# Key rows scaled on ScalarE, norm weights on the queries, reciprocal sums spread by fp32 turns

**Profile.** How to read it: one execution, slowest core, us unless ns; L and a number is a source line. 1 busy time by engine, 2 the same in 40 slices (tenths; PEclk the granted TensorE clock), 3 DMA queues, 4 the chain that set the end, 5 groups by cost and what they waited for, 6 DMA issues and landing times. The chain is left out here.

```text
span 1834.4 us, 28808 instructions
## 1 busy us (share of the span) xinstructions
PE 1597.5 (87%) x10069; PEld 973.7 (53%) x10200; DVE 1222.3 (67%) x2189; ACT 1037.8 (57%) x1842; POOL 1175.7 (64%) x910
## 2 busy tenths in 40 slices
PE   2787899999999988698889999999886899998758
PEld 0375566665666654344545555555433776774323
DVE  7457777877778777492477767677664586657463
ACT  1237667677676766331376667666651385667251
POOL 6536768677676666443588988898752275656361
PEclk9898999999999999999999999999998899999879
DMA  2214455364553446410244444443341165546410
GB/s 115 109 61 104 105 118 135 70 151 91 133 140 75 108 100 138 170 40 1 98 106 129 129 116 88 131 128 90 78 113 60 44 137 129 111 91 136 135 75 24
DMA packets 245615, 188.51 MB, mean 103 GB/s; under 512 B 23472, under 2 KB 237104, under 8 KB 238304
## 3 DMA queue, kind: packets, MB, share of 16 engines
q1 hardware_dynamic: 241104, 148.40, 34.7%
q10 hardware_dynamic: 4368, 38.28, 5.6%
HBM read 76.48 MB, written 1.05 MB: 42 GB/s over the span
## 5 line engine op out<-in xcount | busy, mean ns | idle before, releaser
L919 POOL TENSOR_TENSOR l1x_probs<-l1x_exp,l1x_probs 128x768 bf16<-128x768 f32 x128 | 233.2, 1831 | 85.8 <-ACT l1x_probs L682 85.8
L674 ACT ACTIVATE l1x_exp<-psum,l1x_exp_bias,l1x_q_scale 128x768 f32<-128x768 f32 x128 | 127.1, 993 | 179.2 <-DVE l1x_exp_bias L840 178.8
L31 PE MATMUL psum<-round_weights_hi,context_T_hi 128*128 128x256 bf16 (+1 forms) x640 | 177.2, 277 | 23.7 <-DVE l1x_qT_lo L789 9.1
L919 POOL TENSOR_TENSOR l2x_probs<-l2x_exp,l2x_probs 128x512 bf16<-128x512 f32 x128 | 163.0, 1279 | 37.7 <-ACT l2x_probs L682 37.5
L929 POOL TENSOR_TENSOR round_weights_lo<-round_weights,round_weights_hi 128x1024 bf16<-128x1024 f32 (+1 forms) x60 | 124.1, 2073 | 97.9 <-ACT round_weights_hi L707 97.8
L32 PE MATMUL psum<-round_weights_lo,context_T_hi 128*128 128x256 bf16 (+1 forms) x640 | 177.2, 277 | 0.0
L33 PE MATMUL psum<-round_weights_hi,context_T_lo 128*128 128x256 bf16 (+1 forms) x640 | 177.2, 277 | 0.0
L838 DVE TENSOR_REDUCE l1x_score_max<-psum 128x1 f32<-128x768 f32 x128 | 121.8, 951 | 62.6 <-PE psum L33 62.4
L674 ACT ACTIVATE l2x_exp<-l2x_exp,l2x_exp_bias 128x512 f32<-128x512 f32 x128 | 92.2, 720 | 124.8 <-DVE l2x_exp_bias L834 124.2
L919 POOL TENSOR_TENSOR l3x_probs<-l3x_exp,l3x_probs 128x768 bf16<-128x768 f32 x64 | 116.2, 1819 | 51.7 <-ACT l3x_probs L682 51.6
L862 DVE STREAM_TRANSPOSE l1x_prob_blocks<-l1x_probs 128x768 f32<-128x768 f32 x128 | 124.1, 970 | 21.8 <-POOL l1x_probs L919 21.8
(11 more groups left out here) (393 smaller groups left out, 5028.4 us busy)
## 6 DMA issues: line engine op xcount, KB each, us to landing
l1x_pT<-l1x_prob_blocks SPq DMA_DIRECT2D x512, 96.0 KB, 2.3
l2x_pT<-l2x_prob_blocks SPq DMA_DIRECT2D x512, 64.0 KB, 2.0
l3x_pT<-l3x_prob_blocks SPq DMA_DIRECT2D x256, 96.0 KB, 2.3
round_weights<-l_qkv_dram ACTq DMA_DIRECT2D x12, 1536.0 KB, 6.0
l1x_wo_raw<-l_wo_dram ACTq DMA_DIRECT2D x7, 1024.0 KB, 8.5
l2x_wo_raw<-l_wo_dram ACTq DMA_DIRECT2D x7, 1024.0 KB, 8.5
round_weights<-l_qkv_dram SPq DMA_DIRECT2D x4, 1536.0 KB, 10.5
l3f_w_raw<-l_w_dram SPq DMA_DIRECT2D x6, 1024.0 KB, 11.9
```

The source lines that it names most:

```text
L31: pe.matmul(out, lh, rh, start=first, stop=False)
L674: act.activation(E[:], E[:] if self.rope else c.ps[:, lo:hi], ACT.Exp, bias=self.bias[:, i:i + 1], scale=scale, accum_out=self.sums[:, i:i ...
L919: pool.tensor_tensor(low, self.E[u % 3][:], high, ALU.subtract).then_inc(self.p_lo, 1)
```

**Timings so far.**

- median of 3 runs: 1836.82 us (1836.57 to 1841.39)
- profiled execution: 1836.26 us, its span 1834.4 us
- mean granted clock of TensorE: 0.957 of full speed
- busy: PE: 1597.5 us (87% of the span)
- busy: DVE, ACT, POOL: 1222.3, 1037.8, 1175.7 us (67%, 57%, 64%)

**Task.**

```python
def rms_norm(x, w):
    var = jnp.mean(jnp.square(x), axis=-1, keepdims=True)
    return x * jax.lax.rsqrt(var + EPS) * w
q = rms_norm(q, q_norm_w)              # per head, over its 128 numbers
k = rms_norm(k, k_norm_w)
p = softmax(q @ k.T * scale)           # rows are queries, columns keys
out = (p @ v) @ Wo
```

**Patch.** Three things change, and the code around them stays:

1. In layer 1 the key rows are scaled by ACT (`act_key_rows`, six activations with `k_scale` as their scale) in slot 8, behind `act_block` and ahead of the weights' high parts. DVE's six instructions of slot 7 go. The product of the norm weights is now one number per partition and multiplies the queries: as the scale of L640, and in L789, which becomes a scalar_tensor_tensor.
2. In POOL's function `pool_key_scale` is written ahead of the low part of a probability and one slot later; its place in the queue is what it was.
3. In all three layers the reciprocals are no longer split. Each quad's four columns are spread by four fp32 transposes of a broadcast column in place of eight bf16 matmuls. L852 and L854 go.

```diff
@@ -372,7 +372,7 @@
             "turn_made": self.XN * H, "turn_hi": self.XN * H, "turn_lo": self.XN * H,
-            "scored": U, "max_done": U * (norm or rope), "bias_done": U, "exp_done": U, "recip_done": 3 * Q,
+            "scored": U, "max_done": U * (norm or rope), "bias_done": U, "exp_done": U, "recip_done": Q,
             "recip_made": Q, "recip_saved": Q, "p_hi": U, "p_lo": U, "p_blocks": U,
...
             "p_turned2": 256 * len(range(2, Q, 3)),
@@ -538,14 +538,12 @@
-        self.wait(pe, self.recip_done, 3 * q + 3)
+        self.wait(pe, self.recip_done, q + 1)
         self.wait(pe, self.o_made, q)
...
             i = (4 * q + h) % self.UNITS
-            for part in range(2):
-                last = pe.matmul(self.c.bank(4, P, self.HD, at=h * P),
-                                 self.recip_parts[part][:, i:i + 1].to_broadcast([P, self.HD]), self.c.ident16[:],
-                                 start=part == 0, stop=part == 1)
+            last = pe.transpose(self.c.bank(4, P, self.HD, at=h * P),
+                                self.recip[:, i:i + 1].to_broadcast([P, self.HD]), self.c.ident[:])
         last.then_inc(self.recip_made, 1)
...
     def pe_output(self, pe, q, h, s):
@@ -637,7 +635,9 @@
             cols = slice(t * BANK, (t + 1) * BANK)
-            act.activation(high, made, ACT.Copy)
+            if H == 0 and t == 0:
+                self.wait(act, self.setup_done, 1)
+            act.activation(high, made, ACT.Copy, scale=self.norm_w[:])
             self.wait(act, self.q_steps, 2 * (H - 1) + t + 1)
...
             if t == 0:
@@ -645,6 +645,13 @@
             act.activation(high, made, ACT.Copy, scale=float(HD) ** -0.5).then_inc(self.job_act, 1)
+
+    def act_key_rows(self, act, H):
+
+        self.wait(act, self.k_steps, 2 * H + 2)
+        for i in range(self.KB):
+            last = act.activation(self.key_rows[0][:, i, :], self.k_raw[:, i, :], ACT.Copy, scale=self.k_scale[:, i:i + 1])
+        last.then_inc(self.k_rows, 1)
...
@@ -751,6 +758,9 @@
                     self.act_block(act, H, j)
+            if self.norm:
+                for H in self.half_at(s, 8):
+                    self.act_key_rows(act, H)
             for q in self.quad_at(s, self.PV - 1):
...
             self.act_weights(act, s)
@@ -786,7 +796,7 @@
         if self.norm:
-            dve.tensor_tensor(low, made, high, ALU.subtract).then_inc(self.job_dve, 1)
+            dve.scalar_tensor_tensor(low, made, self.norm_w[:], high, ALU.mult, ALU.subtract).then_inc(self.job_dve, 1)
         else:
...
                .then_inc(self.job_dve, 1)
@@ -796,14 +806,6 @@
         dve.reduce_sum(self.k_sums[:], self.key_rows[0][:], AX.X).then_inc(self.k_sum, 1)
-
-    def dve_key_rows(self, dve, H):
-
-        self.wait(dve, self.k_steps, 2 * H + 2)
-        for i in range(self.KB):
-            last = dve.scalar_tensor_tensor(self.key_rows[0][:, i, :], self.k_raw[:, i, :], self.k_scale[:, i:i + 1],
-                                            self.norm_w[:], ALU.mult, ALU.mult)
-        last.then_inc(self.k_rows, 1)
...
@@ -845,13 +847,8 @@
         cols = slice(4 * q % self.UNITS, 4 * q % self.UNITS + 4)
-        high, low = (w[:, cols] for w in self.recip_parts)
         self.wait(dve, self.exp_done, 4 * (q + 1))
         dve.reciprocal(self.recip[:, cols], self.sums[:, cols]).then_inc(self.recip_done, 1)
-        self.wait(dve, self.recip_done, 3 * q + 1)
-        dve.tensor_copy(high, self.recip[:, cols]).then_inc(self.recip_done, 1)
-        self.wait(dve, self.recip_done, 3 * q + 2)
-        dve.tensor_tensor(low, self.recip[:, cols], high, ALU.subtract).then_inc(self.recip_done, 1)
...
@@ -896,10 +893,6 @@
                     self.dve_key_sums(dve, H)
-                for H in self.half_at(s, 7):
-                    if H == 0:
-                        self.wait(dve, self.setup_done, 1)
-                    self.dve_key_rows(dve, H)
             for q in self.quad_at(s, self.PV + self.pv_last):
...
             for q in self.quad_at(s, self.PV + 9):
@@ -1000,11 +993,12 @@
                 self.pool_output_low(pool, q)
+            if self.norm:
+                for H in self.half_at(s, 7):
+                    self.pool_key_scale(pool, H)
             if 0 <= s - 1 < self.U:
...
             if self.norm:
-                for H in self.half_at(s, 6):
-                    self.pool_key_scale(pool, H)
                 for H in self.half_at(s, 7):
...
                 for H in self.half_at(s, 9):
@@ -1084,7 +1078,6 @@
             self.recip_sb, self.o_sb = c.xn[:, 2, :], c.xn[:, 3, :]
-            self.recip_parts = pair("exp_recip", [P, self.UNITS])
             self.top, self.bias, self.sums, self.recip = (
...
             self.key_rows = [sb(f"key_rows{i}", [P, KB, HD]) for i in range(1 if self.norm else 2)]
@@ -1096,7 +1089,7 @@
                 self.q_scale = [sb(f"q_scale{b}", [P, 2 * GROUP]) for b in range(2)]
-                self.q_norm, self.k_norm, self.norm_w = (sb(n, [P, HD]) for n in ("q_norm_w", "k_norm_w", "norm_w"))
+                self.q_norm, self.k_norm, self.norm_w = (sb(n, [P, 1]) for n in ("q_norm_w", "k_norm_w", "norm_w"))
                 loads = [(self.q_norm, extra["qw"]), (self.k_norm, extra["kw"])]
...
                 self.k_raw, self.k_turn, self.k_cos, self.k_sin = (
@@ -1861,7 +1854,7 @@
     d["l1_wo"] = heads_out(v["L1_xattn_Wo"], 128)
-    d["l1_qw"], d["l1_kw"] = rows(v["L1_xattn_q_norm_w"]), rows(v["L1_xattn_k_norm_w"])
+    d["l1_qw"], d["l1_kw"] = v["L1_xattn_q_norm_w"][:, None], v["L1_xattn_k_norm_w"][:, None]
     d["l2_qkv"] = heads_together(v["L2_xattn_wk"], v["L2_xattn_wv"], v["L2_xattn_wq"], 128)
...
     d.update(rotation_tables(128))
```

**Outcome.** New time over old: 0.9686, so faster.

The changed kernel takes 1780.09 us (median of 4 runs, 1777.94 to 1781.25) against 1836.69 (median of 4, 1835.50 to 1841.39). The ratio is 0.9686, with a 95% interval of 0.9666 to 0.9706: 3.1% faster. The profiled execution has a span of 1779.3 us; 1834.4 - 1779.3 = 55.1 us are to be accounted for.

What follows compares the result with a forecast made beforehand. PE was taken to bound layers 1 and 2, so only its idle stretches or clock matter. Terms 43 - 1.5 + 38 = 79.5, less a fifth 64, gave 1836 - 64 = 1772 us, range 1748 to 1808.

Steps and rivals of the forecast that it cites:

- the six waits and their dips: Layer 1, L500 waiting for DVE's x_state: all six go, 20 us, and clock dips behind them 9.6 us.
- the fifth: Whole sum: a fifth taken off for hidden waits coming back, 79.5 to 64 us; POOL in layer 2 named likeliest.
- The first halves: Layer 1, waits of 6.5 us for key rows and 9.1 us for the query's low part: 9.1 gained, plus 4 in dips.
- of the other 10.1 I take 3.6: First halves outside the third's pair (5.5 us): only 3.6 us goes, since query and key work is simply due at once.
- Key rows late on ACT: Layer 1, slot 8: main term -1.5 us over 16 halves; as a rival, the turn waits 0.4 to 0.8, 1798 us, chance 0.13.
- the slack of +0.2: Slot 8: key rows ready 5.3 us after scores end, PE arrives at 5.5; slack 0.2 us, between +0.7 and -0.4.
- no wait of L500 would exceed 1 us: Sign for layer 1: PE's first turn of the key rows never waits over 1 us.
- The norm weights on the queries: Pointer adds 0.09 us to each of 32 L640, 3 us covered by ACT's idle time; L789 nothing, 0.09 at most.
- The spread: PE, each quad: four fp32 turns 0.44 us against 0.45 for eight spreads, so 0; slower-side rival 1868 us, chance 0.07.
- Layer 3 and the tails: Reciprocal roundings gone: three tails with dips 13 us; layer 3's 5.71 us CAST wait with dip 5.6, three smaller ones 2.
- five such, 8; of the shorter waits ... half: 6: Layer 2, PE's waits at L493 behind DVE's stretched roundings: five of some 1.6 us, 8, and half the rest, 6.
- the layer's tail: Layer 2's last quad: reciprocal roundings of 2.5 us go, with a clock dip of 1.6 behind them.

Runs made afterwards that it cites:

- e2: Changed kernel with the reciprocal roundings and eight bf16 spreads put back, so only key rows move to ACT and norm weights to the queries: 1806.79 us.
- e5: Changed kernel plus six unread two-input instructions (scalar_tensor_tensor, SBUF) on DVE where the key rows were made: 1847.61 us, ratio 1.0060 to the kernel before.
- e9: Changed kernel with the key rows given back to DVE in slot 7, as one-input tensor_scalar between SBUF tiles; norm weights stay on the queries: 1800.25 us.
- e6: Changed kernel plus six unread row maxima of one SBUF input on DVE where the key rows were made: 1778.20 us.
- e4: Changed kernel with ACT's six key rows moved from behind slot 8's query block to ahead of that slot's exp: 1767.11 us.
- e3: Keys-only kernel (roundings still made and waited for) with four fp32 turns in place of the eight bf16 spreads: 1805.54 us.
- e1: Kernel before with the reciprocal part alone: no roundings, four fp32 turns a quad; key rows stay on DVE: 1807.89 us.
- e11: Changed kernel, key rows ahead of exp, layer 2's spread one slot earlier, POOL's output-weight low parts cut to 16 of 512 columns (computation left out): 1757.94 us.

**Why the prediction was right, and where not.**

*Layer 1, the six waits and their dips.* Right. All six waits for `x_state` are gone, and `e2` shows it with this part alone. `e5` and `e9` bring waits back by a stretched form, and `e6`, with as many instructions that aren't stretched, doesn't. The granted clock stood at 1.00 over 300 to 700. The forecast for the stage, with its part of the tails and the fifth taken off, was some 38 us; it gave 38.6. That these two agree is in part luck: without the fifth the terms add up to some 47, and the 9 us that are missing have a cause that the fifth didn't name, ACT's queue (below).

*The first halves.* The step "of the other 10.1 I take 3.6" was right only in that most would stay. The query waits went, 9.1 us, but L500 waits more (3.31 and 4.24 in halves 2 and 3, where it was 1.59 and 2.95), now for the key rows on ACT, and a dip follows as before. The reason that I gave, work simply due at once, was wrong for most of it: `e4` brings the waits for the key rows down to 2.5 us by moving six activations, though 4.1 us of the query waits return.

*Key rows late on ACT.* The term was mis-sized. Six take 1.86 us to the last end, predicted 1.7; one 407 ns, predicted 0.39. With 5.65 us in place of 5.3 the slack of +0.2 became a wait of 0.3, near the bound of -0.4. In most halves that is all. In five it is 11.6 us together, where I had 1.5 for all sixteen. Four stand in the first halves; the fifth, 2.11 us at 644, has a dip of its own (0.63 over 644 to 648). So one sign was missed, that no wait of L500 would exceed 1 us: four do. `e4` prices the place at 13 us. The Trainium skill ("ScalarE: Activation LUTs", What ACT_TABLE_LOAD costs) had given an estimated 1.85 us for the six, and 386 ns for one. The trace agrees: 1.86 us to the last end, and 407 ns for one (386 in `e4`).

*The norm weights on the queries.* Right: L640 takes 676 ns where it took 584, and no wait shows it.

*The spread.* Right at 0: 0.44 us for four, `e3` equal to `e2`. The Trainium skill ("FP8 and Floating Point Precision", TensorE Precision Notes) names four passes for true FP32. By it `e3` would have been an estimated 36 us slower than `e2`; these transposes show nothing of it.

*Layer 3 and the tails.* Layer 3 is right in its mechanism: the 5.71 us CAST and the wait behind it are gone. It gave 11.0 us, forecast some 11, but the match is closer than the measurement: this stage took 291.1 us here, and 286.7 to 290.3 in the experiments that have the same layer 3 (287.7 in `e1`, a gain of 14.3). The tail of layer 2 was wrong, as the next paragraph says.

*Layer 2.* Here a step failed: "five such, 8; of the shorter waits ... half: 6". The wait behind L493 did go, 11.2 of 20.7 us, but 0.8 a pair of halves came back at L533, so that the period gained 0.9 and not 1.6. Up to the last wait of L493 the stage gained 8.0 us. A second step failed beside it, the layer's tail: the roundings and their wait of 3.99 us went, but 4.06 us came back at L533, and this end grew by 0.9 us where I had some 4 less. So the stage gained 7.1 instead of 15. POOL, 349 of 400 us busy, I had named as the likeliest to hold this layer, and `e11` shows it for the steady part; what holds the tail stays open. But I priced all that would come back by one fifth of the whole sum. The sum without it, 79.5, was missed by 24 us: some 11 in layer 2, of which 5 in its tail, 9 in layer 1, which `e4` finds in ACT's queue, and 2 in layer 3. The fifth covered 16 of them and named one cause for three. It was a guess with no row behind its size, so it is in part luck that the forecast of 1772 came within 8 us of the measured 1780.

**What to carry to other kernels.**

Before pricing an instruction on DVE by its duration, look at its minimum beside its maximum, and at what POOL does then: a form that is stretched there (here two SBUF inputs, casts, tensor_scalar between SBUF tiles) can cost as much as the POOL instructions that run beside it, to everything behind it. A reduction (241 to 281 ns), an instruction with a PSUM source (L799, 750 to 753 ns) and the same work on ACT did not stretch. When work moves, its place in the new queue is a price of its own: the same six activations cost 13 us more behind an exp that waits for another engine than ahead of it. When a wait vanishes and the period of a stage does not follow, look for the engine whose work, cut and not moved, shortens the period, and for what that engine itself waits for just before.

**What the runs showed that I had not expected.**

In the attention the stretching falls on DVE almost alone: the six instructions of `e5` take 7.54 us in one half beside four of POOL's that take at most 0.06 us more than their usual time. But those six are short, and POOL's are long. Where DVE's are long too, in the feed-forward part behind layer 1, POOL pays as well (kernel after; L1382 takes 2.02 us at rest, L922 2.13):

```profile
781.02 3.59 DVE L1382 TENSOR_TENSOR l1f_key<-l1f_at_max,l1f_place_value 128x1792 bf16<-128x1792 bf16 x1
...
780.60 6.00 POOL L922 TENSOR_TENSOR round_weights_lo<-round_weights,round_weights_hi 128x1024 bf16<-128x1024 f32 x2
```

The second of POOL's two takes 3.92 us; it ends 2.0 us after DVE's end. A small size is no protection either: the 5.71 us rounding is of 128x4, and it ends with the third of three POOL instructions that started after it (1510.33 to 1515.82). And the place of a stretched group matters more than its length: `e5` lost 67 us on the change, where `e9`, with nearly as much DVE time in its stretched line (82 us, in `e5` 86) but key rows that need no exp, lost 20.
